# Step 7 of a selective scan: delta*u*B by GpSimd instead of VectorE, its decay in PSUM

## The chip, the core and the metric

The program runs on one core of a Trainium2 chip. The metric is the device time of one execution in microseconds (us). In the text DVE is VectorE, ACT is ScalarE, Pool is GpSimd, PE is TensorE and SP is SyncE, which here only issues DMAs.

## What is computed

Four layers run one after the other on an array of 2 x 64 channels and 256 x 256 pixels: x = x + layer(groupnorm(x)). The change lies in the second, two selective scans (Mamba) in series. One scan is, cut to what matters (d is a channel, l a position, n one of 16 states):

```python
delta = softplus(xdbl[..., :dt_rank] @ dt_w.T + dt_b)
dA  = exp(einsum('bld,dn->bldn', delta, A))
dBu = einsum('bld,bln,bld->bldn', delta, Bm, u)
h = dA_t * h + dBu_t                     # over l
y_t = einsum('bdn,bn->bd', h, C_t)
```

## The kernel before, in words

The scan layer (`mamba_layer`) cuts the positions into chunks of T = 1024 and runs 256 tasks: 64 chunks, 2 scans in series, 2 batch items. Their order alternates the two scans, so that one task's front (projections, delta, u, delta*u) and another one's back (gating, norm, output) run beside the main part of a third.

The main part of a task is 16 steps n = 0 to 15. A step treats 32 channels x 4 states on 128 partitions: j = n % 4 picks the channels, q = n // 4 the quarter of four states. A step needs

- the decay exp(delta*A): ACT, `decay` (L1151), from a spread copy of delta (`d_bc`) into one of four SBUF tiles `da`, or into PSUM (`px`) for the steps in `POOL_X`, in the order of the list `DECAYS` (L794);
- the product delta*u*B. For steps 0 to 7 and 12 to 15, PE spreads B into PSUM (`px`, L991) and DVE multiplies it with the spread delta*u (`du_bc`) into PSUM (L1274). For the steps in `POOL_X`, now 8 to 11, Pool multiplies `du_bc` with a spread copy of B in SBUF (`b_bc`) into `xs` (L1316, `front_x`), at the places of `POOL_X_AT`: after its multiply of steps 0, 2, 3 and 5;
- the scan itself, on DVE (L1280), into one of 8 slots of `h`;
- h*C on Pool in place (L1324), with the spread copy of C of the quarter (`c_bc`, two buffers), and the sum over states on PE (`add_y`, L1005), which adds four steps at a time into `py`.

Each engine runs its list in the order written. Pool's list per task is the 16 multiplies h*C with, between them, the four `xs`, delta*u of the next task (`du`, after step 10), the norm's product (`zc`, after step 13) and, in every fourth task, the output sum (`xo`, after step 0). DVE adds the gate (`yg`, after step 2, L1247) and, in every fourth task, statistics (after step 6). PE runs, late in a task, add_y of quarter 1, B of quarter 3, and the sum of quarter 2.

All spreads are DMAs of 512 KB on SP's queue, issued in the order written, and each with its own wait ahead of it. The order within a task is: C of quarter 1, loads of the next chunk, C of quarter 2, stores, the rows of C and B to DRAM, C of quarter 3, then `spread_first` for the next task. C of quarter 3 goes into the buffer of quarter 1, so it waits for Pool's multiply of step 7 (`m2_done`, L876). `spread_first` is

```python
            def spread_first(t):
                for j in range(J - 1):
                    spread_delta(t, j)
                spread_b(t)
                spread_du(t, 0)
                spread_delta(t, J - 1)
                spread_c(t, 0)
                for j in range(1, J):
                    spread_du(t, j)
```

where `spread_delta` (L884) waits for the last decay of the current task that reads `d_bc[j]`, `spread_b` (L872) for the last `xs` of the current task and for the rows in DRAM, `spread_du` (L890) for DVE's product of step 12 + j and for `du` by Pool. The du_0 to du_3 of the texts below are these four, and step j of a task is the first that reads du_j.

Of the kernel before, what the change touches and what calls it, by code (L numbers as in the profile page):

```python
# [10 lines left out]
ALU = mybir.AluOpType  # L11
# [667 lines left out]
def mamba_layer(nc, dram, bn1, bn2, L, T):  # L679
# [4 lines left out]
    J = 4  # L684
    Q = 4

    POOL_X = (8, 9, 10, 11)
    NX = len(POOL_X)
    NM = N - NX
    PAD = 8  # L690
# [1 line left out]
    with ctx:  # L692
        def sb(name, shape, dt=FP32):
            return ctx.enter_context(nc.sbuf_tensor(name, shape, dt))
# [33 lines left out]
        c_bc = [sb(f"c_bc{i}", [128, T]) for i in range(2)]  # L728
        da = [sb(f"da{i}", [128, T]) for i in range(4)]
        h = sb("h", [128, 8, T + PAD])  # L730
        b_bc = sb("b_bc", [128, T])
        xs = [sb(f"xs{i}", [128, T]) for i in range(NX)]
        yg = sb("yg", [128, T])
        sq = rs = yg
# [20 lines left out]
        c_in = [sem(f"c_broadcast_in{i}") for i in range(2)]  # L755
        d_in = [sem(f"delta_broadcast_in{j}") for j in range(J)]
        du_in = [sem(f"du_broadcast_in{j}") for j in range(J)]
        b_in = sem("b_broadcast_in")
        xs_done = sem("pool_dbu_ready")
        b_ps = sem("b_in_psum")  # L760
        y_sum = sem("y_summed")
# [27 lines left out]

        GATE_AT, STATS_AT = 2, 6  # L790
        OUT_AT, DU_AT, ZN_AT = 0, 10, 13
        POOL_X_AT = {0: 0, 2: 1, 3: 2, 5: 3}

        DECAYS = (0, 1, 2, 3, 4, 5, 6, 7, 12, 13, 8, 14, 9, 10, 15, 11)  # L794
        TILED = tuple(n for n in range(N) if n not in POOL_X)

        class Task:
# [36 lines left out]
        def _(eng):  # L834
# [32 lines left out]
            def spread_b(t):  # L867
                if t.from_(1):
                    eng.wait_ge(xs_done, t.nth(NX - 1, NX) - NX)
                eng.wait_ge(c_out, 16 * t.nth())  # L870
                first = POOL_X[0] // 4 * 4
                eng.dma_start(b_bc[:, :], dram["c_rows"][t.par, first:first + 4, :].partition_broadcast(32)).then_inc(b_in, 16)  # L872

            def spread_c(t, q):
                if t.from_(1) or q >= 2:
# [180 lines left out]
        def _(act):  # L1056
# [81 lines left out]
            def decay(t, n):  # L1138
                if n < J:
                    act.wait_ge(d_in[n], 16 * t.nth())  # L1140
                if n in POOL_X:
                    out = px[(t.par + n) % 2]
                    act.wait_ge(scanned, t.nth(n - 2, N))
                else:
                    out = da_of(t, n)
                    at = TILED.index(n) - 4
                    if at >= 0:
                        act.wait_ge(scanned, t.nth(TILED[at], N))
                    elif t.from_(1):
                        act.wait_ge(scanned, t.nth(TILED[at], N) - N)  # L1150
                nc.scalar.activation(out[:, :], d_bc[:, n % J, :], ACT.Exp,  # L1151
                                     scale=a_neg[t.l][:, n:n + 1]).then_inc(da_done, 1)
# [5 lines left out]

            def main(t, before, after, done):
                decay(t, 3)  # L1160
                if after and after.l == 0:
                    norm_hx(after)
                decay(t, 4)
                if before:
                    keep_state(before, 3)
                decay(t, 5)
                if after:
                    front_silu(after)
                decay(t, 6)
                decay(t, 7)  # L1170
                if after:
                    front_bc(after)
                decay(t, 12)
                keep_state(t, 0)
                if after:
                    front_soft(after)
                decay(t, 13)
                decay(t, 8)
                decay(t, 14)
                decay(t, 9)  # L1180
                decay(t, 10)
                decay(t, 15)
                decay(t, 11)
                if before:
                    back_z(before)
                keep_state(t, 1)
                if before:
                    back_ln(before)
                    back_rstd(before)
                for n in range(3):  # L1190
                    if after:
                        decay(after, n)
                    if n == 0:
                        keep_state(t, 2)
                if before:
                    back_norm(before)
# [15 lines left out]
        def _(dve):  # L1212
# [42 lines left out]
            def main(t, before, after, done):  # L1255
                near, far = px[t.par], px[1 - t.par]

                dbu = {**{n: (near, far) for n in range(3)}, 3: (near, near), **{n: (far, near) for n in range(4, 7)}, 7: (far, far),
                       **{n: (near, far) for n in range(12, 15)}, 15: (near, near)}
                for n in range(N):  # L1260
                    q, j = n // J, n % J
                    if n in POOL_X:
                        a, x = px[(t.par + n) % 2], xs[POOL_X.index(n)]
                        dve.wait_ge(xs_done, t.nth(POOL_X.index(n), NX))
                    else:
                        b, x = dbu[n]
                        a = da_of(t, n)
                        if j == 0:
                            dve.wait_ge(b_ps, t.nth(min(q, Q - 2), Q - 1))
                        if q == 0:  # L1270
                            dve.wait_ge(du_in[j], 16 * t.nth())
                        if n or before:
                            dve.wait_ge(scanned, t.nth(n, N) - 1)
                        nc.vector.tensor_tensor(out=x[:, :], in0=b[:, :], in1=du_bc[:, j, :], op=ALU.mult).then_inc(m1_done, 1)  # L1274
                        dve.wait_ge(m1_done, t.nth(TILED.index(n), NM))
                    dve.wait_ge(da_done, t.nth(DECAYS.index(n), N))
                    if j == 0 and (n >= 8 or t.from_(1)):
                        dve.wait_ge(y_sum, t.nth(q, Q) - 2)
                        dve.wait_ge(st_done, t.nth(q, Q) - 2)
                    nc.vector.tensor_tensor_scan(h[:, n % 8, PAD:T + PAD], a[:, :], x[:, :], state[:, 2 * t.l + t.b, n:n + 1],  # L1280
                                                 ALU.mult, ALU.add).then_inc(scanned, 1)
                    if before and n == GATE_AT:
                        gate(before)
                    if done is not None and n == STATS_AT:
                        statistics(done)
# [5 lines left out]
        @block.gpsimd  # L1291
        def _(pool):
            def front_du(t):
                pool.wait_ge(dl_done, t.nth())
                pool.wait_ge(u_done, t.nth(1, 2))
                if t.from_(1):
                    pool.wait_ge(m1_done, t.nth(3, NM) - NM)
                nc.gpsimd.tensor_tensor(out=du[:, :], in0=delta[:, :], in1=u[t.par][:, :], op=ALU.mult).then_inc(du_done, 1)

            def back_zn(t):  # L1300
                pool.wait_ge(rs_done, t.nth(1, 2))
                nc.gpsimd.tensor_tensor(out=zc[:, :], in0=zc[:, :], in1=rs[:, :], op=ALU.mult).then_inc(zn_done, 1)

            def output(k):
                pool.wait_ge(lno_done, 2 * k + 2)
                pool.wait_ge(xr_in, 16 * k + 16)
                nc.gpsimd.tensor_tensor(out=xo[:, :], in0=xo[:, :], in1=xr[:, :], op=ALU.add).then_inc(xo_done, 1)

            def front_x(t, i):
                n = POOL_X[i]  # L1310
                if i == 0:
                    pool.wait_ge(b_in, 16 * t.nth())
                pool.wait_ge(du_in[n % J], 16 * t.nth())
                if t.from_(1):
                    pool.wait_ge(scanned, t.nth(n, N) - N)
                nc.gpsimd.tensor_tensor(out=xs[i][:, :], in0=du_bc[:, n % J, :], in1=b_bc[:, :], op=ALU.mult).then_inc(xs_done, 1)  # L1316

            def main(t, before, after, done):
                for n in range(N):
                    q, j = n // J, n % J  # L1320
                    pool.wait_ge(scanned, t.nth(n, N))
                    if j == 0:
                        pool.wait_ge(c_in[q % 2], 16 * t.nth(q // 2, 2))
                    nc.gpsimd.tensor_tensor(out=h[:, n % 8, 0:T], in0=h[:, n % 8, PAD:T + PAD], in1=c_bc[q % 2][:, :],  # L1324
                                            op=ALU.mult).then_inc(m2_done, 1)
                    if n in POOL_X_AT:
                        front_x(t, POOL_X_AT[n])
                    if done is not None and n == OUT_AT:
                        output(done)
                    if after and n == DU_AT:  # L1330
                        front_du(after)
                    if before and n == ZN_AT:
                        back_zn(before)

            front_du(FIRST)
            whole_run(main)
            back_zn(LAST)
            output(NK - 1)
# [961 lines left out]
```

## Time and profile before

| | us |
|---|---|
| median of 3 runs (19274.17 to 19281.36) | 19279.74 |
| the profiled execution, its own time | 19279.87 |
| its span, first to last instruction | 19278.1 |
| DVE busy | 18044.9 (94%) |
| Pool busy | 17264.4 (90%) |
| PE busy | 13115.2 (68%) |
| ACT busy | 11279.7 (59%) |

The page cuts the span into 40 slices. Slices 4 to 32 are alike: that is the scan layer, some 14,000 of the 19,278 us, with DVE and Pool both at 9 tenths or more. The time outside the span is 1.8 us. A timeline row gives the start, the duration, the engine, the line, the operation with what it writes and reads, and a count where rows are merged; in brackets stands the time the engine was idle just before, and what ended it. A row of SP gives the issue of a DMA; the landing is told by another view.

### The profile page before, as it was taken

The page shows a single profiled execution, that of the slowest core. Times are in us where ns is not written, and L with a number is a line of the kernel's source. Part 1 is how long each engine was busy: PE and PEld are TensorE (multiplying, and loading weights), DVE is VectorE, ACT ScalarE, POOL GpSimd, SP SyncE. Part 2 cuts the span into 40 slices and gives each one's busy share as a digit, 9 for nine tenths or more (in the row PEclk, how much of TensorE's full clock was granted, in tenths as well). Part 3 has the DMA queues.
Part 4 walks back from the last instruction along what each step waited for, and adds up shares of the span by engine and source line. Part 5 has one row for each costly group of instructions (what it writes and reads, how often), then busy time and mean ns, then how long its engine had stood idle before and what let it go on. Part 6 is the DMA issues. An engine that isn't in the chain of part 4 may idle for free. (4 is left out here: it accounts for less than half of the span.)

```text
span 19278.1 us, 147925 instructions
## 1 busy us (share of the span) xinstructions
PE 13115.2 (68%) x45790; PEld 4732.6 (25%) x45790; DVE 18044.9 (94%) x11642; ACT 11279.7 (59%) x12399; POOL 17264.4 (90%) x7417
## 2 busy tenths in 40 slices
PE   4876666666666666666666666666666678888885
PEld 2321111111111111111111111111111144444444
DVE  5989999999999999999999999999999979999996
ACT  1116666666666666666666666666666556666663
POOL 3989999999999999999999999999999969999991
PEclk8997777777777777777777777777777789999997
DMA  4335555555555555555555555555555511111114
GB/s 125 114 107 136 140 135 136 136 139 139 137 135 135 139 139 138 135 135 138 139 137 136 135 137 139 138 136 135 136 139 139 126 30 27 33 33 31 29 29 145
DMA packets 616198, 2249.23 MB, mean 117 GB/s; under 512 B 74881, under 2 KB 92147, under 8 KB 591091
## 3 DMA queue, kind: packets, MB, share of 16 engines
q1 hardware_dynamic: 610146, 2232.63, 44.9%
q10 hardware_dynamic: 5265, 7.14, 0.1%
q8 instruction: 368, 6.03, 0.1%
q14 instruction: 419, 3.43, 0.1%
HBM read 990.77 MB, written 174.96 MB: 60 GB/s over the span
## 5 line engine op out<-in xcount | busy, mean ns | idle before, releaser
L1324 POOL TENSOR_TENSOR h<-h,c_bc 128x1024 f32<-128x1024 f32 x4096 | 9603.0, 2357 | 791.6 <-DVE h L1280 746.2
L1280 DVE TENSOR_TENSOR_SCAN h<-da,state,px 128x1024 f32<-128x1024 f32 x3072 | 7210.1, 2347 | 109.6
L1151 ACT ACTIVATE da<-d_bc,a_neg 128x1024 f32<-128x1024 f32 x3072 | 3492.9, 1144 | 2615.9 <-DVE h L1280 2587.7
L1005 PE MATMUL py<-h,ysel 128*32 128x512 f32 x16384 | 2743.3, 802 | 2548.8 <-POOL h L1324 2548.5
L1274 DVE TENSOR_TENSOR px<-px,du_bc 128x1024 f32<-128x1024 f32 x3072 | 3783.7, 1232 | 312.6 <-PE px L991 89.1
L1910 POOL TENSOR_TENSOR acc<-acc,ta 128x1024 f32<-128x1024 f32 (+1 forms) x1040 | 2424.4, 2340 | 398.6 <-DVE acc L1810 295.4
L1316 POOL TENSOR_TENSOR xs<-du_bc,b_bc 128x1024 f32<-128x1024 f32 x1024 | 2409.9, 2353 | 0.0
L1280 DVE TENSOR_TENSOR_SCAN h<-px,state,xs 128x1024 f32<-128x1024 f32 x1024 | 2316.9, 2326 | 0.0
L1810 DVE SCALAR_TENSOR_TENSOR p_c<-zb,w_dw,p_c 128x1024 f32<-128x1024 f32 (+1 forms) x1560 | 1986.7, 1274 | 43.7 <-PE p_c L1582 11.2
L991 PE MATMUL px<-cf,bsel 32*128 32x512 f32 x3072 | 1335.6, 956 | 913.0 <-DVE h L1280 913.0
L1151 ACT ACTIVATE px<-d_bc,a_neg 128x1024 f32<-128x1024 f32 x1024 | 1144.2, 1117 | 894.4 <-DVE h L1280 880.1
L1005 PEld LDWEIGHTS py<-h,ysel 128*32 128x32 f32 x16384 | 509.8, 131 | 4376.6 <-POOL h L1324 3156.7
L1709 ACT ACTIVATE ta<-zb,w_dw 128x1024 f32<-128x1024 f32 (+1 forms) x1040 | 1169.2, 1129 | 302.8 <-POOL acc L1910 281.1
L1565 PE MATMUL p_i<-basis,v 128*128 128x128 f32 x6144 | 948.7, 291 | 437.4 <-ACT zb L1688 406.6
L962 PE MATMUL pm<-hx,w_tap 128*128 128x512 f32 x1024 | 765.8, 916 | 541.7 <-ACT hx L1072 541.7
L1582 PE MATMUL p_c<-zb,diag 128*128 128x512 f32 x2064 | 993.2, 615 | 150.2 <-DVE acc L1810 121.0
L674 POOL TENSOR_TENSOR apr<-apr 128x1024 f32<-128x1024 f32 x390 | 912.3, 2358 | 97.9 <-DVE apr L653 73.8
L1565 PEld LDWEIGHTS p_i<-basis,v 128*128 128x128 f32 x6144 | 777.2, 193 | 851.0 <-issue 550.9
L970 PE MATMUL pm<-hy,w_res 64*128 64x512 f32 x512 | 482.3, 1094 | 645.7 <-ACT u L1082 645.7
L1688 ACT ACTIVATE zb<-p_i 128x384 f32<-128x384 f32 x1024 | 523.8, 512 | 575.9 <-PE p_i L1565 564.3
L991 PEld LDWEIGHTS px<-cf,bsel 32*128 32x128 f32 x3072 | 329.4, 255 | 2029.0 <-issue 1409.7
L1112 ACT ACTIVATE yg<-pm,eps_c 128x1024 f32<-128x1024 f32 x256 | 285.1, 1114 | 919.3 <-PE pm L933 919.3
(219 smaller groups left out, 19476.1 us busy)
## 6 DMA issues: line engine op xcount, KB each, us to landing
d_bc<-delta SPq DMA_DIRECT2D x1024, 512.0 KB, 8.5
du_bc<-du SPq DMA_DIRECT2D x1024, 512.0 KB, 8.6
c_bc<-c_rows_dram SPq DMA_DIRECT2D x1024, 512.0 KB, 5.4
b_bc<-c_rows_dram SPq DMA_DIRECT2D x256, 512.0 KB, 8.1
hx<-x_dram SPq DMA_DIRECT2D x252, 256.5 KB, 6.3
st_x<-in_x_dram SPq DMA_DIRECT2D x32, 1024.0 KB, 4.9
ax<-in_x_dram SPq DMA_DIRECT2D x64, 512.0 KB, 3.4
xr<-x_dram SPq DMA_DIRECT2D x64, 512.0 KB, 6.1
```

The costliest lines, as they stand in the source:

```text
L991: last = nc.tensor.matmul(px[(t.par + q // 3 + q) % 2][:, cut], bsel[rows, q, :], cf[rows, cut], start=True, stop=True)
L1005: last = nc.tensor.matmul(py[32 * j:32 * j + 32, cut], ysel[:, :], h[:, (4 * q + j) % 8, cut], start=False, stop=(q == Q - 1))
L1151: nc.scalar.activation(out[:, :], d_bc[:, n % J, :], ACT.Exp, scale=a_neg[t.l][:, n:n + 1]).then_inc(da_done, 1)
L1274: nc.vector.tensor_tensor(out=x[:, :], in0=b[:, :], in1=du_bc[:, j, :], op=ALU.mult).then_inc(m1_done, 1)
L1280: nc.vector.tensor_tensor_scan(h[:, n % 8, PAD:T + PAD], a[:, :], x[:, :], state[:, 2 * t.l + t.b, n:n + 1], ALU.mult, ALU.add).then_inc(s ...
L1316: nc.gpsimd.tensor_tensor(out=xs[i][:, :], in0=du_bc[:, n % J, :], in1=b_bc[:, :], op=ALU.mult).then_inc(xs_done, 1)
L1324: nc.gpsimd.tensor_tensor(out=h[:, n % 8, 0:T], in0=h[:, n % 8, PAD:T + PAD], in1=c_bc[q % 2][:, :], op=ALU.mult).then_inc(m2_done, 1)
L1565: last = nc.tensor.matmul(p_i[:, c], v[j // 2 % 2][:, j % 2, c], basis[:, 1, :], start=True, stop=True)
L1582: last = nc.tensor.matmul(p_c[odd(s, u)][:, i * 512:i * 512 + rows * W], diag[:, oc, t, :], zb[b][:, oc, y:y + rows, dx:dx + W], start=(t ...
L1709: nc.scalar.activation(ta[odd(s, u)][t][:, 0:n * W].rearrange("p (y x) -> p y x", y=n), zb[b][:, oc, y:y + n, dx:dx + W], ACT.Identity, sc ...
L1810: nc.vector.scalar_tensor_tensor(out=out, in0=zb[b][:, oc, y:y + n, dx:dx + W], scalar=w_dw[:, oc, m:m + 1], in1=other, op0=ALU.mult, op1= ...
L1910: nc.gpsimd.tensor_tensor(out=acc[h][oc][:, c], in0=acc[h][oc][:, c], in1=ta[o][t][:, c], op=ALU.add).then_inc(added, 1)
```

## The change

Step 7 joins the steps whose product Pool makes. `POOL_X` has five steps now, with a fifth `xs` tile; their order on Pool is 8, 9, 10, 7, 11, after the multiplies of steps 0, 2, 3, 4 and 5. As step 7's B rows are those of quarter 1, a second spread B tile is loaded on SP's queue, by one more 512 KB DMA right behind the first. DVE no longer makes the product of step 7, whose scan reads the decay from PSUM and the product from `xs`. That decay is made later on ACT, behind the Softplus of the next task and step 13's decay, and it waits for DVE's product of step 6 (the last reader of that PSUM tile). The four `da` tiles now rotate over 11 steps a task.

```diff
-    POOL_X = (8, 9, 10, 11)
+    POOL_X = (8, 9, 10, 7, 11)
...
-        b_bc = sb("b_bc", [128, T])
+        b_bc = {q: sb(f"b_bc{q}", [128, T]) for q in (1, 2)}
...
-        b_in = sem("b_broadcast_in")
+        b_in = {q: sem(f"b_broadcast_in{q}") for q in (1, 2)}
...
-        POOL_X_AT = {0: 0, 2: 1, 3: 2, 5: 3}
-
-        DECAYS = (0, 1, 2, 3, 4, 5, 6, 7, 12, 13, 8, 14, 9, 10, 15, 11)
+        POOL_X_AT = {0: 0, 2: 1, 3: 2, 4: 3, 5: 4}
+
+        DECAYS = (0, 1, 2, 3, 4, 5, 6, 12, 13, 7, 14, 8, 15, 9, 10, 11)
...
                 eng.wait_ge(c_out, 16 * t.nth())
-                first = POOL_X[0] // 4 * 4
-                eng.dma_start(b_bc[:, :], dram["c_rows"][t.par, first:first + 4, :].partition_broadcast(32)).then_inc(b_in, 16)
+                for q in (2, 1):
+                    eng.dma_start(b_bc[q][:, :], dram["c_rows"][t.par, 4 * q:4 * q + 4, :].partition_broadcast(32)).then_inc(b_in[q], 16)
...
                     out = px[(t.par + n) % 2]
-                    act.wait_ge(scanned, t.nth(n - 2, N))
+                    if n == 7:
+
+                        act.wait_ge(m1_done, t.nth(TILED.index(6), NM))
+                    else:
+                        act.wait_ge(scanned, t.nth(n - 2, N))
...
                 decay(t, 6)
-                decay(t, 7)
...
                 decay(t, 13)
+                decay(t, 7)
+                decay(t, 14)
                 decay(t, 8)
-                decay(t, 14)
+                decay(t, 15)
                 decay(t, 9)
                 decay(t, 10)
-                decay(t, 15)
                 decay(t, 11)
...
-                dbu = {**{n: (near, far) for n in range(3)}, 3: (near, near), **{n: (far, near) for n in range(4, 7)}, 7: (far, far),
+                dbu = {**{n: (near, far) for n in range(3)}, 3: (near, near), **{n: (far, near) for n in range(4, 7)},
...
-                if i == 0:
-                    pool.wait_ge(b_in, 16 * t.nth())
+                if n in (7, 8):
+                    pool.wait_ge(b_in[n // J], 16 * t.nth())
...
-                nc.gpsimd.tensor_tensor(out=xs[i][:, :], in0=du_bc[:, n % J, :], in1=b_bc[:, :], op=ALU.mult).then_inc(xs_done, 1)
+                nc.gpsimd.tensor_tensor(out=xs[i][:, :], in0=du_bc[:, n % J, :], in1=b_bc[n // J][:, :], op=ALU.mult).then_inc(xs_done, 1)
```

## Rows read from the trace of the kernel before

**Rows 1.** Windows view, 10 ms of scans: busy us per engine, granted clock, DMA share, GB/s.
```profile
4000.00:14000.00 10000.00, 6547.76 (x19737) 1863.48 (x19736) 9725.24 (x5392) 6281.62 (x6672) 9454.24 (x4067) 0.73 0.54 137
```

**Rows 2.** DVE's gate, view of its line: ns min/median/max, first and last start.
```profile
L1247 DVE TENSOR_TENSOR yg<-py,sr x256: 1197/1198/1225, 1482.6 to 15430.1; 128x1024 f32<-128x1024 f32 x128
```

**Rows 3.** The page's groups: Pool's h*C; busy us, mean ns, idle before it.
```profile
L1324 POOL TENSOR_TENSOR h<-h,c_bc 128x1024 f32<-128x1024 f32 x4096 | 9603.0, 2357 | 791.6 <-DVE h L1280 746.2
```

**Rows 4.** DVE's timeline, one task: scans 0, 2, 6, 8-11; step 12; next steps 0, 1.
```profile
8037.03 2.35 DVE L1280 TENSOR_TENSOR_SCAN h<-da,state,px 128x1024 f32<-128x1024 f32 x1
...
8044.47 2.35 DVE L1280 TENSOR_TENSOR_SCAN h<-da,state,px 128x1024 f32<-128x1024 f32 x1
...
8060.12 2.35 DVE L1280 TENSOR_TENSOR_SCAN h<-da,state,px 128x1024 f32<-128x1024 f32 x1
...
8066.04 9.05 DVE L1280 TENSOR_TENSOR_SCAN h<-px,state,xs 128x1024 f32<-128x1024 f32 x4
8075.19 1.23 DVE L1274 TENSOR_TENSOR px<-px,du_bc 128x1024 f32<-128x1024 f32 x1
...
8091.16 2.35 DVE L1280 TENSOR_TENSOR_SCAN h<-da,state,px 128x1024 f32<-128x1024 f32 x1
8093.61 1.23 DVE L1274 TENSOR_TENSOR px<-px,du_bc 128x1024 f32<-128x1024 f32 x1
```

**Rows 5.** Pool's timeline, the same task: multiply 2, multiplies 7-10, du.
```profile
8046.90 2.35 POOL L1324 TENSOR_TENSOR h<-h,c_bc 128x1024 f32<-128x1024 f32 x1 [0.43 <-DVE h L1280]
...
8066.20 9.28 POOL L1324 TENSOR_TENSOR h<-h,c_bc 128x1024 f32<-128x1024 f32 x4 [0.34 <-DVE h L1280]
8075.44 2.35 POOL L1298 TENSOR_TENSOR du<-delta,u 128x1024 f32<-128x1024 f32 x1
```

**Rows 6.** Pool's timeline, earlier task: first and eleventh of operations without a wait between.
```profile
7931.85 2.37 POOL L1316 TENSOR_TENSOR xs<-du_bc,b_bc 128x1024 f32<-128x1024 f32 x1
...
7955.03 11.60 POOL L1324 TENSOR_TENSOR h<-h,c_bc 128x1024 f32<-128x1024 f32 x5
```

**Rows 7.** SP's timeline, two bursts: start and duration of DMA issues.
```profile
8014.44 0.54 SPq L877 DMA_DIRECT2D c_bc<-c_rows_dram  x1
...
8029.55 6.47 SPq L890 DMA_DIRECT2D du_bc<-du  x3
...
8068.57 0.51 SPq L877 DMA_DIRECT2D c_bc<-c_rows_dram  x1
...
8074.66 2.52 SPq L872 DMA_DIRECT2D b_bc<-c_rows_dram  x1
8077.86 1.52 SPq L890 DMA_DIRECT2D du_bc<-du  x1
...
8083.72 6.49 SPq L890 DMA_DIRECT2D du_bc<-du  x3
```

**Rows 8.** View of line 890, the one DMA issued at 8083.72 (du_1).
```profile
DMA to landing us min/median/max: 8.9/8.9/8.9
```

**Rows 9.** View of line 890, the one DMA issued at 8029.55 (du_1).
```profile
DMA to landing us min/median/max: 7.8/7.8/7.8
```

**Rows 10.** View of line 884, the DMA issued at 8070.47 (third delta).
```profile
DMA to landing us min/median/max: 10.7/10.7/10.7
```

**Rows 11.** B's DMA: issue ns min/median/max over 1 ms; landing of that at 8074.66.
```profile
L872 SPq DMA_DIRECT2D b_bc<-c_rows_dram x19: 2265/2467/4162, 7910.4 to 8897.6; - x19
...
DMA to landing us min/median/max: 8.4/8.4/8.4
```

**Rows 12.** Waits view, DVE, the same 10 ms: us in total, times, longest us.
```profile
DVE px L1274 <- DMA du_bc<-du: 4.5, 7, 1.4
```

**Rows 13.** PE's timeline after multiply 7: sum of quarter 1, B of quarter 3.
```profile
8068.60 3.64 PE L1005 MATMUL py<-h,ysel 128*32 128x512 f32 x16 [7.62 <-POOL h L1324]
8072.90 2.08 PE L991 MATMUL px<-cf,bsel 32*128 32x512 f32 x4 [0.67 <-DVE h L1280]
```

**Rows 14.** Windows view around these: busy us per engine, granted clock, DMA share, GB/s.
```profile
8068.00:8073.00 5.00, 3.74 (x18) 0.69 (x18) 5.00 (x4) 4.55 (x5) 5.00 (x3) 0.50 0.65 155
```

## The prediction

> **What bounds the kernel now.** The page's slices show one long even stretch, the scan layer: the change touches nothing else. Over 10 ms of it VectorE (DVE) is busy 97% and GpSimd (Pool) 95% [rows 1], so each nearly sets the pace alone, and I went by the pace of one task. DVE gates each task once; first to last of 256 gates is 15430.1 - 1482.6 us, over 255 steps **54.70 us a task** [rows 2]. A task whose DVE never waits lasts 8091.16 - 8037.03 = 54.13 us [rows 4]; the rest is the statistics of every fourth task and short waits. Pool waits 791.6 us in all before its multiply h*C [rows 3], 3.1 us a task. So at first sight DVE is the bound, Pool has 3 us to spare, and taking DVE work to Pool should pay.
>
> Two other clocks have to be read first. **The DMA queue.** SP issues in order. At the end of each task's step 7 comes a burst: C of quarter 3 (it waits for Pool's multiply of step 7), three delta spreads, B, du_0, delta_3, C of quarter 0, du_1 to du_3. In two bursts C goes out at 8068.57 and 8014.44 and du_1 at 8083.72 and 8029.55 [rows 7], which land 8.9 and 7.8 us later [rows 8, 9]: C to du_1 landed takes 24.05 and 22.91, mean **23.5 us**. DVE needs du_1 for step 1 of the next task, at 8093.61 in the first burst [rows 4], 1.0 us after it landed. In 10 ms it waited for such a landing 7 times, up to 1.4 us [rows 12]: hidden, with a thin cover. **The closed loop.** Burst, du_1, step 1, Pool's step 7 of that task, next burst: that is a cycle once per task, and it must fit into 54.70. Now it takes 23.5 + 29.1 (step 1's product at 8039.48, that is 8037.03 + 3.72 - 1.27, to C at 8068.57), 52.6 us: 2 us to spare.
>
> **The change, part by part.**
> *DVE loses one product a task.* From scan 6 to scan 8 is 8066.04 - 8060.12 = 5.92 us [rows 4]. Scans without a product follow each other at 9.05/4 = 2.26, so it becomes 4.52: 1.40 us less, 54.70 to 53.30.
> *Pool gains one product a task.* Ten operations in a row without a wait span 7955.03 - 7931.85 [rows 6], 2.318 us each. Pool has 16 h*C, 4 xs, du, zn and a quarter of an xo, 22.25 operations; with one more 23.25 x 2.318 = 53.9 us. Pool alone would then allow 54.70 - 53.9 = 0.8 us a task. It is no longer a spare engine.
> *Pool's place.* The added xs7 lies between the multiplies of steps 4 and 5, xs11 stays after step 5's. It therefore delays step 7's multiply, which releases C and the whole burst. Count from A, the start of step 1's product: scan 1 at +1.27, scan 2 one step of 3.72 later (half of 8044.47 - 8037.03), Pool's multiply 2 another 2.43 after that (8046.90 - 8044.47) [rows 4, 5], so at A + 7.42. From there Pool has xs9, 3, xs10, 4, xs7, 5, xs11, 6, 7: nine steps of 2.318 = 20.86 to the start of multiply 7, 2.36 to its end: C is issued at **A + 30.64** instead of A + 29.1. DVE's own pace would have scan 7 visible to Pool at 1.27 + 19.37 (scan 1, at 8040.75, to scan 6) + 2.26 + 2.43 = A + 25.3, and multiply 7 starts at A + 28.3. This 3 us is the cover of all that happens before scan 7: the statistics, the decay of step 7 (one Exp moved behind the Softplus on ScalarE, now into PSUM, waiting for product 6 instead of a scan) and xs7 itself, done at A + 7.42 + 6 x 2.318 = A + 21.3, before scan 7 at A + 22.9. If that cover is gone each us counts in full.
> *The second B spread.* 512 KB more on SP's queue, ahead of du_0. Its waits (the last xs, the C rows in DRAM) are the first B's and past by then, so it holds SP only by its transfer. But the burst is a full queue: the third delta lands at 8070.47 + 10.7 = 8081.2 [rows 10], B at 8074.66 + 8.4 = 8083.1, and DVE waits for what follows it. So every transfer put ahead moves du_0 to du_3 by its own length. Price: 1.9 us by the distance of those landings, 2.47 us by SP's median hold on a B issue with the queue full [rows 11]; below, zero, if a gap in the queue takes it (SP stood idle 0.68 us before du_0 at 8077.86 [rows 7], but landings went on). I take 1.9, since landings are what DVE waits for.
> The Trainium skill (DMA: Bandwidth & Descriptors, Specifications) gives a fabric ceiling of 435 GB/s; an estimate by that page is 1.2 us for these 512 KB, and the sum below would be 0.7 us a task lower, some 19,450. The 1.9 of the landings speaks against it.
> *What waits behind.* Behind the second B in SP: du_0, delta_3, C of quarter 0, du_1 to du_3. du_0 is needed one step of 3.72 us earlier than du_1 but goes out 5.9 us earlier (8077.86 against 8083.72), so du_1 is the late one. Step 7's scan now waits for xs and a PSUM decay as steps 8 to 11 do. The scans of 8 to 11, PE's work and the tile sizes stay; the da buffers rotate over 11 steps instead of 12, each decay still four tiled scans behind. These I cost at nothing, under the 3 us above.
>
> **The sum.** The loop becomes 23.5 + 1.9 + 30.64 = **56.04 us**, above Pool's 53.9 and DVE's 53.3, and it has no other slack in it: DVE will wait for du_1, Pool for the scan after it. 56.04 - 54.70 = +1.34 a task, over 255 tasks +342 us. The profiled run took 19279.87 (span 19278.1), the median of three is 19279.74, so the same base: 19280 + 342, with a little for turns in which du_2 is the late one, **19630 us**, +1.8%.
>
> **The rivals.**
> *(a) Faster: the queue hides B, Pool is the bound.* Mechanism: if the added transfer costs du_1 nothing, the loop is 23.5 + 30.64 = 54.1, Pool 53.9, and 54.1 decides: -0.6 x 255 = -150, 19130. It decides only if B's price is under 0.4 us and (b) doesn't hold. For it: DVE and Pool busy 97 and 95% look like the bound. Against: the landings follow each other without a gap.
> *(b) No change: PE's chain after step 7.* After multiply 7 PE adds its quarter into y (3.64 us at a granted clock of 0.50, the lower level of 1.2 GHz, after 7.62 us idle) and only then spreads B of quarter 3 (2.08) for DVE's step 12 [rows 13, 14]. Multiply 7 being later, step 12's product waits: 30.64 + 5.8 + 18.42 (8075.19 to 8093.61) = 54.9 us, +0.16 a task, 19320. It decides if B is free and PE stays at the lower clock. Before, scan 10 came last there.
> *(c) B half hidden:* 0.8 to 1.5 us instead of 1.9, loop 54.95 to 55.6, 19340 to 19510.
> *(d) Dearer:* B takes 2.47 or more, and du_2 or an xo in front of multiply 1 adds to it: over 56.6, 19770 to 20000.
> *(e) The change doesn't get step 7 off DVE's critical part,* because its decay comes late behind the Softplus. The 3 us of cover hide that as long as the burst is the bound; it gives the forecast's time.
>
> **How the numbers follow.** The forecast's own band, loop 55.6 to 56.6 with (e) in it: 19510 to 19770, chance 0.60. (d) 0.18, (c) 0.09, (b) 0.06, (a) 0.07. The range leaves out (a), part of (b) and the end of (d): 19320 to 19860. About 0.2% is what a measurement of this kernel can tell from no change, 39 us; (b) lies at that border and counts mostly as same. Faster 0.07, same 0.06, slower 0.87.
>
> **What would show it.** Right: gates 56.0 apart; product lines of steps 0 to 3 waiting for DMA du about 1 us a task (hardly ever before); C to du_1 landed near 25.4; C issued 30.6 after step 1's product; DVE less busy, near 93%, Pool near 96%; DMA unchanged outside the burst. Wrong: gates 54 apart with Pool's idle near zero (a), waits on PE before step 12 with none on du (b), or du_1 landing within 24 us of C. A second B that lands less than 1 us behind the first would be the term that failed.

## The result: 1.0% slower

The changed kernel takes **19476.55 us** (median of four runs, 19467.30 to 19484.25) against 19279.95 for the kernel before beside it: ratio 1.0103, 95% interval 1.0088 to 1.0118. The profiled execution's span is 19478.8 us. The sign, the mechanism and the range of the forecast held; its size, +350 us, was nearly twice the measured +197. The time lies below the forecast's own band (19510 to 19770, chance 0.60) and in the band of rival (c), B half hidden (19340 to 19510, chance 0.09).

The gates, for [rows 2], in the view of their line (ns min/median/max, first and last start), and the same 10 ms of scans in the windows view (busy us of PE, weight loads, DVE, ACT and Pool, granted clock, DMA share, GB/s), for [rows 1]:

```profile
L1251 DVE TENSOR_TENSOR yg<-py,sr x256: 1196/1198/1225, 1480.6 to 15632.7; 128x1024 f32<-128x1024 f32 x128
```

```profile
4000.00:14000.00 10000.00, 6307.61 (x19464) 1806.03 (x19464) 9365.97 (x5137) 6179.31 (x6580) 9714.14 (x4192) 0.73 0.56 145
```

The pace is (15632.7 - 1480.6)/255 = **55.50 us a task** instead of 54.70; times 255 that is 204 us, all of the loss. DVE is busy 94% (97 before), Pool 97% (95): work did move from one to the other, but DVE, which hardly waited before, now does. What it waits for is in the waits view (same 10 ms: us in total, times, longest us), for [rows 12]:

```profile
DVE px L1278 <- PE px L991: 235.6, 216, 2.8
DVE px L1278 <- DMA du_bc<-du: 135.1, 158, 3.0
DVE h L1284 <- ACT px L1155: 101.1, 99, 1.9
DVE px L1278 <- DVE h L1284: 1.4, 3, 0.5
```

Before, the du row had 4.5 us in 7 waits; it now has 135.1 us in 158, in 180 tasks. The wait for PE grew from 64.2 us, in the same view of the kernel before, to 235.6 us:

```profile
DVE px L1274 <- PE px L991: 64.2, 91, 0.7
```

Step by step, over 240 tasks of the trace, DVE now waits for du before step 1's product 166 times (160.3 us in all) and before step 2's 54 times (37.5 us), and for PE before step 12's product 178 times (237.2 us), where it never waited in the kernel before. Step 7's scan waits for its decay (third row), which it never did either. Pool's multiplies wait 444.5 us in all instead of 791.6 [rows 3].

One turn of the loop, from the timelines of SP (DMA issues) and DVE, for [rows 4, 7]:

```profile
8110.40 0.54 SPq L877 DMA_DIRECT2D c_bc<-c_rows_dram  x1
8111.04 5.51 SPq L884 DMA_DIRECT2D d_bc<-delta  x3
8116.64 4.81 SPq L872 DMA_DIRECT2D b_bc<-c_rows_dram  x2
8121.54 0.56 SPq L890 DMA_DIRECT2D du_bc<-du  x1
8122.19 0.55 SPq L884 DMA_DIRECT2D d_bc<-delta  x1
8122.80 4.03 SPq L877 DMA_DIRECT2D c_bc<-c_rows_dram  x1
8126.92 6.94 SPq L890 DMA_DIRECT2D du_bc<-du  x3
```

```profile
8079.76 1.23 DVE L1278 TENSOR_TENSOR px<-px,du_bc 128x1024 f32<-128x1024 f32 x1
...
8135.05 1.23 DVE L1278 TENSOR_TENSOR px<-px,du_bc 128x1024 f32<-128x1024 f32 x1 [0.96 <-DMA du_bc<-du]
```

The landing of the one DMA issued at 8126.92 (du_1), view of line 890:

```profile
DMA to landing us min/median/max: 8.1/8.1/8.1
```

From step 1's product (8079.76) to C of quarter 3 (8110.40) it is 30.64 us, to the digit what the sum had. du_1 goes out at 8126.92 and lands 8.1 us later, 24.6 after C, and the next step 1 starts at that moment. So the loop is closed, as forecast, but through a burst of 24.6 and not of 25.4.

### The profile page after: what moved, and what is told of

Same layout as the page of the kernel before. It is cut to its first block and busy times, and to the rows that moved or that the text cites. A ratio compares the mean times of both kernels' runs of the same rounds, so it can differ in the third digit from the quotient of the medians.

```text
span 19478.8 us, 148437 instructions
## 1 busy us (share of the span) xinstructions
PE 12911.6 (66%) x45790; PEld 4692.3 (24%) x45790; DVE 17723.6 (91%) x11386; ACT 11257.6 (58%) x12399; POOL 17818.9 (91%) x7673
## 5 line engine op out<-in xcount | busy, mean ns | idle before, releaser
L1328 POOL TENSOR_TENSOR h<-h,c_bc 128x1024 f32<-128x1024 f32 x4096 | 9581.2, 2363 | 444.5 <-DVE h L1284 436.5
L1284 DVE TENSOR_TENSOR_SCAN h<-da,state,px 128x1024 f32<-128x1024 f32 x2816 | 6609.0, 2347 | 100.5
L1155 ACT ACTIVATE da<-d_bc,a_neg 128x1024 f32<-128x1024 f32 x2816 | 3221.9, 1144 | 2352.2 <-DVE h L1284 2242.0
L1278 DVE TENSOR_TENSOR px<-px,du_bc 128x1024 f32<-128x1024 f32 x2816 | 3468.2, 1232 | 707.2 <-PE px L991 328.7
L1284 DVE TENSOR_TENSOR_SCAN h<-px,state,xs 128x1024 f32<-128x1024 f32 x1280 | 2894.6, 2328 | 140.2 <-ACT px L1155 140.1
L1320 POOL TENSOR_TENSOR xs<-du_bc,b_bc 128x1024 f32<-128x1024 f32 x1280 | 3019.1, 2359 | 0.0
L1155 ACT ACTIVATE px<-d_bc,a_neg 128x1024 f32<-128x1024 f32 x1280 | 1422.0, 1111 | 714.6 <-DVE h L1284 580.1
L991 PE MATMUL px<-cf,bsel 32*128 32x512 f32 x3072 | 1268.4, 911 | 388.7 <-DVE h L1284 388.4
L933 PE MATMUL pm<-u,w_bc 128*64 128x512 f32 x1024 | 768.3, 894 | 8.6 <-ACT sr L1088 8.2
```

What stands on the lines that cost most here:

```text
L991: last = nc.tensor.matmul(px[(t.par + q // 3 + q) % 2][:, cut], bsel[rows, q, :], cf[rows, cut], start=True, stop=True)
```

## The experiments

The table gives, for each run, us a task from the first and last gate, and means over 240 tasks read from the issues and landings of the trace: C of quarter 3 after the start of step 1's product; Pool's du ended, and du_1 landed, after C; and what DVE waited for du and for PE in the 10 ms.

| kernel | median us | a task | C after step 1 | du ended | du_1 landed | wait du | wait PE |
|---|---|---|---|---|---|---|---|
| before | 19279.95 | 54.70 | 29.66 | 9.23 | 23.39 | 4.5 | 64.2 |
| changed | 19476.55 | 55.50 | 31.10 | 9.22 | 24.28 | 135.1 | 235.6 |
| e1 one B | 19369.69 | 55.01 | 31.12 | 9.22 | 23.35 | 61.7 | 239.8 |
| e2 three B | 19502.10 | 55.56 | 31.01 | 9.22 | 24.42 | 156.1 | 215.8 |
| e3 step 11's product late | 19236.98 | 54.55 | 29.35 | 11.52 | 25.09 | 161.1 | 51.7 |
| e4 both B early | 19339.58 | 54.95 | 31.12 | 9.22 | 22.86 | 22.2 | 256.7 |
| e5 before, Pool more | 19375.63 | 55.07 | 31.14 | 9.22 | 23.23 | 47.0 | 103.5 |
| e6 B and delta early | 19372.90 | 55.07 | 32.93 | 7.51 | 21.72 | 63.3 | 237.8 |
| e7 delta early, 11 late | 19376.93 | 55.12 | 31.28 | 9.60 | 23.84 | 265.6 | 41.3 |
| e8 before, B and delta early | 19270.51 | 54.68 | 31.26 | 7.63 | 21.94 | none | 64.6 |
| e9 C behind du_1 | 19398.22 | 55.14 | 31.42 | 9.22 | 22.10 | 40.9 | 288.9 |
| e10 split B, 11 late, C behind du_1 | 19082.53 | 53.91 | 29.62 | 11.52 | 22.61 | 24.5 | 41.2 |
| e11 as e10, du early | 19071.23 | 53.91 | 29.62 | 4.61 | 21.13 | 1.6 | 45.3 |
| e12 as e4, half a sum | 19198.26 | 54.42 | 31.19 | 9.21 | 22.76 | 73.7 | 108.3 |

In e1 to e5 theory 1 is that of the prediction: the closed loop over the burst, with PE's chain after multiply 7 close below it. From e6 on it is what the runs before had left of that, and each expectation says what.

**e1_one_b: the second B taken out.** Pool's product of step 7 uses the B rows of quarter 2.

```diff
-                for q in (2, 1):
+                for q in (2,):
                     eng.dma_start(b_bc[q][:, :], ...).then_inc(b_in[q], 16)
...
-                if n in (7, 8):
-                    pool.wait_ge(b_in[n // J], 16 * t.nth())
+                if n == 8:
+                    pool.wait_ge(b_in[2], 16 * t.nth())
...
-                ... in1=b_bc[n // J][:, :], op=ALU.mult).then_inc(xs_done, 1)
+                ... in1=b_bc[2][:, :], op=ALU.mult).then_inc(xs_done, 1)
```

> The changed kernel without its second B transfer: Pool's product of step 7 reads the B rows of quarter 2, so y of step 7 is made from the wrong B rows; all else, the Pool and DVE work too, is that of the changed kernel. Theory 1, the burst (C of quarter 3 to du_1 landed, now 24.3 us) closes the loop with Pool's multiply 7 (31.1 us): du_1 lands 0.9 us (the difference of the two traces so far) to 1.9 us (the distance of landings) sooner, the loop is 53.5 to 54.5, and Pool (53.9) or PE's chain after multiply 7 (54.9) takes over: 54.0 to 54.9 us a task, 19100 to 19330 us, with DVE hardly waiting for du. Theory 2, PE's chain after multiply 7 sets the pace (DVE waits longer for PE than for du in the changed kernel, 235.6 against 135.1 us in 10 ms): the transfer changes nothing, 19480. Theory 3, Pool is the bound with one product more: 19480 too.

Measured 19369.69, ratio to before 1.0052 [1.0035, 1.0069]: 107 us faster than the changed kernel, 55.01 a task. Theories 2 and 3 as the whole cause fall: no engine's work changed. Theory 1's band, 19100 to 19330, is missed by 40 us, though: the transfer is worth only 0.9 us of landing and 0.5 a task, and 0.3 over the kernel before are left without it.

**e2_three_b: a third B of 512 KB** (the allocation of its tile is left out below).

```diff
+                eng.dma_start(b_bc[3][:, :], dram["c_rows"][t.par, 4:8, :].partition_broadcast(32)).then_inc(b_in[1], 16)
...
-                    pool.wait_ge(b_in[n // J], 16 * t.nth())
+                    pool.wait_ge(b_in[n // J], (32 if n == 7 else 16) * t.nth())
```

> The changed kernel with a third B transfer of 512 KB in the burst, into a tile that nobody reads, behind the other two. It doubles the suspected cost. Theory 1: C to du_1 landed grows by 0.9 to 1.9 us and each us counts: 56.4 to 57.4 us a task, 19700 to 19960. Theories 2 and 3: 19480, as no engine's work changes.

Measured 19502.10 (1.0119 [1.0104, 1.0135]), 26 us slower than the changed kernel, which the intervals don't part, where 220 to 480 were expected. By its time alone this run fits theories 2 and 3; it is e1 that speaks against them. du_0 lands 1.2 us later (19.14 after C, 17.94 in the changed kernel), but du_1 only 0.14 later: between du_0 and du_1 the queue made the time up. "Every transfer put ahead moves du_0 to du_3 by its own length" is wrong. No wait of SP explains the third B: ahead of du_0 and of C of quarter 0 SP has only some 0.1 us between two issues, in the changed kernel and here. Why du_1 is hardly later stays open.

**e3_xs11_late: Pool's product for step 11 behind multiply 7.**

```diff
-        POOL_X_AT = {0: 0, 2: 1, 3: 2, 4: 3, 5: 4}
+        POOL_X_AT = {0: 0, 2: 1, 3: 2, 4: 3, 7: 4}
```

> The changed kernel with Pool's product for step 11 moved from behind multiply 5 to behind multiply 7; the amount of work is the same on every engine. Theory 1: multiply 7 and with it C of quarter 3 come 2.3 us sooner, the loop is 55.4 - 2.3 = 53.1, and Pool at 53.9 decides: 53.9 to 54.2 us a task, 19080 to 19150. Theory 2: PE's chain starts 2.3 us sooner too: the same gain, so this run does not part 1 from 2. Theory 3: the order changes nothing, 19480.

Measured 19236.98 (0.9979 [0.9970, 0.9989]): faster than before and far from the 19480 of theory 3, but 87 us above the band of theory 1: the order of the same work on Pool is worth 240 us. C comes 1.75 us sooner and the wait for PE falls from 235.6 to 51.7, but the loop does not get 2.3 shorter: du now ends 11.52 after C and du_1 lands at 25.09. C is not the start of the burst's last part here; Pool's du is. DVE's waits:

```profile
DVE px L1278 <- DMA du_bc<-du: 161.1, 183, 2.7
...
DVE px L1278 <- PE px L991: 51.7, 82, 0.8
```

**e4_b_early: both B ahead of C of quarter 3.**

```diff
                 for j in range(J - 1):
                     spread_delta(t, j)
-                spread_b(t)
...
+                if after:
+                    spread_b(after)
                 spread_c(t, 3)
```

> The changed kernel with both B transfers issued ahead of C of quarter 3 (they wait for the last xs and for the rows in DRAM, both done by then), so that they run while SP waits for multiply 7. Theory 1: the burst loses both, 2.8 us, C to du_1 lands at 21.5 and the loop is 52.6; Pool (53.9) or PE's chain after multiply 7 (54.9) takes over: 19080 to 19330. Theory 2: PE's chain doesn't see it, 19480. Theory 3: 19480.

Measured 19339.58 (1.0032 [1.0019, 1.0045]), just above theory 1's band and far below the 19480 of the others. du_1 lands 22.86 after C, not 21.5. SP's and Pool's timelines show why:

```profile
8044.49 0.51 SPq L877 DMA_DIRECT2D c_bc<-c_rows_dram  x1
8045.10 5.46 SPq L884 DMA_DIRECT2D d_bc<-delta  x3
8053.77 0.54 SPq L890 DMA_DIRECT2D du_bc<-du  x1
8054.41 0.86 SPq L884 DMA_DIRECT2D d_bc<-delta  x1
8056.04 3.34 SPq L877 DMA_DIRECT2D c_bc<-c_rows_dram  x1
```

```profile
8051.35 2.35 POOL L1304 TENSOR_TENSOR du<-delta,u 128x1024 f32<-128x1024 f32 x1
```

SP is through with the deltas at 8050.56 and stands idle until du ends at 8053.70; C of quarter 0 then waits for multiply 11, and du_1 is behind it. With the Bs gone, SP waits for Pool. In the changed kernel the two Bs hold SP for 4.5 us in the mean, but du_1 lands only 1.4 us later there (24.28 against 22.86): inside the burst they largely take the place of that wait. DVE now hardly waits for du (22.2 us), yet the pace is 54.95: something else holds it, and its longest wait is for PE.

**e5_pool_more: Pool's part alone, on the kernel before.**

```diff
                         front_x(t, POOL_X_AT[n])
+                    if n == 4:
+                        nc.gpsimd.tensor_tensor(out=xs_more[:, :], in0=du_bc[:, 3, :], in1=b_bc[:, :], op=ALU.mult)
```

> The kernel before with one more product on Pool after multiply 4, into a tile that nobody reads: Pool's part of the change alone, DVE keeps its product of step 7 and no B transfer is added. Theory 1, the closed loop over the DMA burst and PE's chain after multiply 7 don't hold DVE's product of step 7, so taking it from DVE was worth nothing: this kernel pays what the changed one with a single B transfer pays (55.0 us a task): 54.9 to 55.2, 19330 to 19400 us. Theory 2, DVE's 1.4 us saved a task are in the changed kernel's time: without that saving this one is slower by it, 56.2 to 56.6 us a task, 19660 to 19760.

Measured 19375.63 (1.0054 [1.0039, 1.0069]), theory 1. It differs from e1, the same kernel with DVE relieved of step 7's product, by 6 us, which the intervals don't part. **The 1.40 us a task that the change takes from DVE are worth nothing here**, and the operation given to Pool costs 0.37 a task. (e1 also has step 7's late decay, for which DVE waits 87.8 us in the 10 ms, 0.5 us a task, and e5 has not: the two runs together show what relief and late decay are worth in sum.)

**e6_b_d_early: the three deltas too ahead of C** (as e4, with the loop over `spread_delta` moved in front of `spread_c(t, 3)`).

> The changed kernel with both B transfers and the first three delta spreads issued ahead of C of quarter 3, so that SP sends them while it would wait for multiply 7. Theory 1 (revised): in the burst du_1 queues behind C of quarter 0, which waits for Pool's multiply 11 (issued 11.6 to 12.2 us after C of quarter 3) and then for a full queue; with the queue emptied du_1 lands at 18 to 20 instead of 24.3 and DVE no longer waits for it. What is left is PE's chain after multiply 7, 54.9 us by the sum: 54.8 to 55.0, 19300 to 19360, with DVE waiting for PE before step 12 as long as in the changed kernel. Theory 2: PE's chain isn't a bound by itself, and Pool at 53.9 is reached: 19080 to 19150.

Measured 19372.90 (1.0051 [1.0036, 1.0066]), worse than e4. The revised theory failed: du_1 lands at 21.72 and not at 18 to 20. Counted from the end of Pool's du it is 14.21 us; in the kernel before 14.16, in the changed one 15.06, in e4 13.64. Emptying the queue ahead of du_0 does not shorten du_0, delta_3, C and du_1 themselves: from the issue of du_0, which in the changed kernel comes 1.6 us after the end of du, to the landing of du_1 it is 14.14 us, against 13.44 there. C goes out later besides, 1.7 us after multiply 7 instead of right behind it, since the deltas now in front of it wait for the decays of steps 8 to 10.

**e7_d_early_xs11_late: deltas early, Bs not, step 11's product late.**

> The changed kernel with the three delta spreads ahead of C of quarter 3 (the B transfers stay behind it) and Pool's product for step 11 behind multiply 7. Both loops get shorter: du_1 by the emptier queue, PE's chain by 1.7 to 2.3 us. Theory 1: Pool's own work of 53.9 us is what is left: 54.0 to 54.3 a task, 19100 to 19180, Pool over 98% busy. Theory 2, the landing of du_1 is 8 us of its own and not the queue: the 54.55 of the kernel with step 11's product late stay: 19220 to 19250.

Measured 19376.93 (1.0051 [1.0034, 1.0068]), outside both. PE's wait is down to 41.3, and DVE waits for du_1 in nearly every task (234 of 240; 265.6 us for du, the most of all). From step 1's product to the end of du it is 31.28 + 9.60 = 40.88, as in e3 (29.35 + 11.52 = 40.87); du to du_1 landed is 14.24 against 13.57. So by these rows the loop is 55.1 against 54.4. Of the 0.7 us more, 0.54 lie in C of quarter 0, which lands 11.65 us after du's end instead of 11.11. Why the same four transfers take longer behind an emptier queue stays open.

**e8_before_b_d_early: the kernel before in e6's order.**

> The kernel before with its B transfer and the three delta spreads ahead of C of quarter 3, the same issue order as in the run above, without the change. DVE is its bound and it hardly waits for DMAs: 54.4 to 54.7 us a task, 19200 to 19280 by either theory. It is the yardstick for the changed kernel in this order.

Measured 19270.51, ratio 0.9998 [0.9988, 1.0007]. The kernel before takes nothing from another order of its DMAs, as it hardly waits for them. Another place for its last product on Pool was not tried on it.

**e9_c0_behind_du1: du_1 ahead of C of quarter 0.**

```diff
                 spread_delta(t, J - 1)
+                spread_du(t, 1)
                 spread_c(t, 0)
-                for j in range(1, J):
+                for j in range(2, J):
                     spread_du(t, j)
```

> The changed kernel with one exchange on SP: du_1 goes out ahead of C of quarter 0 instead of behind it. Theory 1, DVE's step 1 waits for what queues ahead of du_1: C's transfer (1.5 us between the landings of delta_3 and C) goes from behind it, du_1 lands at about 22.8 instead of 24.3 and the loop is 53.9; then PE's chain after multiply 7 (54.9 by the sum) is what is left, as in the kernels with one B and with B early (55.0): 54.9 to 55.1, 19340 to 19390. Theory 2, these runs' common 55.0 is not PE's chain but the landing of du_2, which stays where it is: 55.3 to 55.5, 19430 to 19480.

Measured 19398.22 (1.0066 [1.0050, 1.0081]), just above theory 1's band, below theory 2's. du_1 lands 2.2 us sooner, the wait for du falls to 40.9, and the wait for PE rises to 288.9 us, the highest of all: the other bound takes over. The rest is a new wait (waits view, Pool):

```profile
POOL h L1329 <- DMA c_bc<-c_rows_dram: 161.8, 119, 4.3
```

**e10_split_b: both chains shortened.** Step 11's product late as in e3; the B of quarter 1 ahead of C of quarter 3, that of quarter 2 where it was, behind the three deltas; du_1 ahead of C of quarter 0 as in e9.

```diff
-            def spread_b(t):
+            def spread_b(t, q):
                 if t.from_(1):
-                    eng.wait_ge(xs_done, t.nth(NX - 1, NX) - NX)
+                    eng.wait_ge(xs_done, t.nth(POOL_X.index(4 * q + 3), NX) - NX)
...
+                if after:
+                    spread_b(after, 1)
                 spread_c(t, 3)
```

> The changed kernel with Pool's product of step 11 behind multiply 7, B of quarter 1 sent ahead of C of quarter 3 (it waits only for step 7's product), B of quarter 2 where it was, and du_1 ahead of C of quarter 0. Multiply 7 and PE's chain come 1.7 to 2.3 us sooner; but Pool's du, which sends du_0 to du_3 on their way (du_1 landed 13.6 to 15.1 us after its end in all runs so far), stays where it was. Theory 1, the chain from Pool's du over du_0, delta_3 and du_1 to step 1 is the DMA part of the loop: 54.2 to 54.6, 19150 to 19250. Theory 2, Pool's own work is the only bound left: 53.9 to 54.1, 19080 to 19120.

Measured **19082.53** (0.9900 [0.9885, 0.9914]), 1.0% faster than the kernel before and 2.0% faster than the change as it was made, theory 2. The gates, DVE's waits for PE and du, Pool's longest wait, and the windows view:

```profile
L1254 DVE TENSOR_TENSOR yg<-py,sr x256: 1197/1198/1226, 1477.9 to 15225.6; 128x1024 f32<-128x1024 f32 x128
```

```profile
DVE px L1281 <- PE px L994: 41.2, 82, 1.1
DVE px L1281 <- DMA du_bc<-du: 24.5, 35, 2.6
```

```profile
POOL h L1331 <- DVE h L1287: 22.2, 41, 1.5
```

```profile
4000.00:14000.00 10000.00, 6343.14 (x20026) 1797.13 (x20024) 9634.91 (x5284) 6344.20 (x6770) 9973.22 (x4311) 0.75 0.60 149
```

53.91 us a task is 23.25 operations of Pool at 2.318, and Pool is busy 9973 of 10000 us. With du_1 ahead of C its landing is 11.1 us after the end of du, so even the late du of this order is in time but for the 24.5 us above.

**e11_split_b_du: du earlier as well** (`DU_AT` 7 instead of 10).

> As the kernel above, and Pool makes du right behind step 11's product, after multiply 7 instead of after multiply 10: three operations, 6.9 us, sooner. Theory 1: the chain from du to step 1 starts sooner (du_0 goes out when DVE's product of step 12 is done, about 7 to 9 us after C), du_1 lands 2 to 4 us sooner against DVE's steps and DVE no longer waits for it: Pool's own 53.9 is left, 53.9 to 54.2, 19080 to 19150, faster than the kernel above. Theory 2: du's place is nothing, equal to the kernel above within 20 us.

Measured 19071.23 (0.9895 [0.9878, 0.9911]), within 20 us of e10, theory 2: du_1 lands 1.5 us sooner and the wait for du is gone (1.6 us), but Pool had no time left to win.

**e12_half_sum: PE's chain by itself,** on e4's order.

```diff
-                for i in range(2):
+                for i in range(1 if q == 1 else 2):
                     cut = slice(i * HALF, (i + 1) * HALF)
```

> The changed kernel with both B transfers ahead of C of quarter 3 (that order alone gave 19340 us, 55.0 a task), and PE adds only the first 512 positions of quarter 1's four steps into y: the second half of that sum is left out, so y lacks it. It takes some 1.8 of the 3.64 us from PE's work between multiply 7 and B of quarter 3; Pool, DVE and the DMAs keep theirs. Theory 1, that chain is the bound once the burst has slack: 54.1 to 54.4 us a task (du_1 had 1.0 us of slack and Pool needs 53.9), 19130 to 19210, and DVE's wait for PE before step 12 goes from 256.7 us in 10 ms to under 100. Theory 2, the common 55.0 is Pool's order or the landing of du: 19320 to 19345, the wait for PE falls and another takes its place.

Measured 19198.26 (0.9958 [0.9941, 0.9974]), in theory 1's band: 141 us less than e4 from PE work alone. DVE's wait for PE, e4 first, then e12:

```profile
DVE px L1280 <- PE px L993: 256.7, 232, 2.8
```

```profile
DVE px L1280 <- PE px L993: 108.3, 164, 1.4
```

It stays a little above the 100 expected, and the wait for du comes back (73.7 us), so that the du chain seems to be the next bound again; no run parts it from Pool's own work there. The chain in the changed kernel, PE's and DVE's timelines, for [rows 13], with step 12's product in this turn and in the next:

```profile
8055.65 3.64 PE L1005 MATMUL py<-h,ysel 128*32 128x512 f32 x16 [12.32 <-POOL h L1328]
8059.22 2.08 PE L991 MATMUL px<-cf,bsel 32*128 32x512 f32 x4
```

```profile
8061.35 1.23 DVE L1278 TENSOR_TENSOR px<-px,du_bc 128x1024 f32<-128x1024 f32 x1 [2.54 <-PE px L991]
...
8115.77 1.23 DVE L1278 TENSOR_TENSOR px<-px,du_bc 128x1024 f32<-128x1024 f32 x1 [0.65 <-PE px L991]
```

PE waited 12.32 us for multiply 7, adds for 3.64, spreads B for 2.08, and DVE's step 12 starts right after. The first is a turn with Pool's output sum, where C comes late; the next, a plain one, waits 0.65 us. The mean over 240 tasks is 1.0 us.

## Why the prediction came out as it did

*Right: what bounds it.* Two engines at 97 and 95% did not decide; the loop over the burst did. The waits for du grew from 7 to 158, and e5 beside e1 shows that DVE's relief is worth nothing. By the means of the table the loop before is 29.66 + 23.39 = 53.05 us, with 1.65 of cover. (The prediction had 52.6: its turn, with C at 29.1, was of the shortest kind.) The change adds 1.44 by Pool's place and 0.89 by the burst; 0.15 of the cover is left, and some 0.8 us shows as time. PE's chain is the second bound, some 0.5 us below: e1 and e4 shorten the burst alone and stop at 55.01 and 54.95.

*Right: Pool's place.* 30.64 us from step 1's product to C was measured to the digit in a plain turn, and it is the median of the plain ones. The mean is 31.10: where Pool makes the output sum after step 0, every fourth task, its later operations come after one another without a gap, and C comes at 32.1. The prediction named that only under the dearer rival. Some plain turns are late too, where Pool waits longer for step 2's scan. Together this is +0.46 us a task that the sum lacked.

*Wrong in size: the second B.* The step that failed reads "the burst is a full queue ... every transfer put ahead moves du_0 to du_3 by its own length. Price: 1.9 us". Measured: 0.9 us (23.39 to 24.28), a third one 0.14. Two things were off. The 1.9 was the distance from a delta to B; the second B lands 1.35 us behind the first in the mean. And in the kernel before the burst was not a full queue: SP waits for Pool there in two places, ahead of du_0 for du (0.5 us in the mean) and ahead of C of quarter 0 for multiply 11 (0.2), and du_1 stands behind both. I saw the 0.68 us ahead of du_0 [rows 7] and put them aside because landings went on. In the changed kernel both waits are gone, so the added B did go into them; e4 shows the wait open, 3.2 us long. That the waits are all that hid it is not shown: the third B found none and still cost du_1 only 0.14. What came out is rival (c), B half hidden, to which I gave 0.09; and the sign that I named for a failed term, a second B less than 1 us behind the first, did not show it. The sum with the measured terms is 31.10 + 24.28 = 55.38 and 0.15 us of slack a task, 55.5. Against the forecast's 56.04 the burst is 1.1 shorter (24.28 for 25.4, nearly all of it B), C's mean 0.46 later, and 0.15 of slack is left. The loop's old 23.5 was right to 0.1.

*Right: rival (b).* The sum gave 54.9 us for PE's chain after multiply 7; with the burst relieved (e1, e4) the pace is 55.0, and e12 shortens it by PE's work alone. The total is partly luck: in e1 C comes 31.12 after step 1 and not 30.64, and step 12's product 5.29 after C and not 5.8. I had it as what happens if B is free; it is also why shortening one chain alone (e3, e4) brings only part of what both bring (e10).

*Right: Pool's floor.* 53.9 was forecast for rival (a); e10 and e11 run at 53.91. The condition was wrong: a free B would not have been enough, as e1 shows.

*(e)* The decay of step 7 does come late, 101.1 us of waits in 10 ms. Its cover held: in 240 tasks of the changed kernel Pool never waits for DVE before multiply 7. And e3 keeps 84.9 us of them and e10 58.6, at paces of 54.55 and 53.91.

*Off: the burst's anchor.* I counted from C. In e3, e6 and e7 the landing of du_1 followed the end of du by 13.6 to 14.2 us, wherever C was. Where nothing else is queued in front, du is the start of the chain. In the changed kernel the Bs are, du_0 goes out 1.6 us after the end of du, and there counting from C holds. The operation added on Pool lengthens the loop by more (1.44 us) than the B transfer (0.89), but in time the two cost much the same: 0.37 us a task for the operation alone (e5), 0.49 for the B transfer (e1 to changed).

## What to carry to other kernels

Before moving work from a busy engine to one with some idle time, follow what the receiving engine releases, not only how full it is: here the added operation stood ahead of the ones that start the next task's DMAs and PE's next spread, and two loops through them were within 2 us of the pace. Price such a loop by its links, one full turn, and look for waits inside a burst before calling its queue full, as they can hide what is added in front of them. When a change loses, try the same work in another order first: moving one operation, one transfer and one issue here turned 1.0% slower into 1.0% faster than before.

## What the runs showed of the hardware

- Transfers of 512 KB that follow each other on one queue did not add up. A second B moved the landing of du_1 by 0.93 us (e1 to changed); a third one moved that of du_0 by 1.2 us and that of du_1, three transfers on, by 0.14. In the means of the changed kernel the second B, from DRAM, landed 1.35 us behind the first, and a spread out of SBUF within the burst 2.1 to 3.2 us behind the transfer before it.
- The chain du_0, delta_3, C, du_1 took 13.6 to 15.1 us from the end of du whether none, two, three or five of the transfers ahead of it had been moved away. Why an emptier queue doesn't shorten it, and was 0.7 us slower in one order (e7 against e3), wasn't settled.
- Pool ran 10 ms with 27 us of idle time at 2.318 us an operation beside DVE at 96%: neither its operations nor DVE's got longer by more than 0.3% (e10 against the kernel before: Pool's h*C 2.364 and 2.357 us, DVE's scans 2.347 and 2.347 with a tiled decay, 2.328 and 2.326 with one in PSUM).
